# A decoder layer on one core: late context products and a second norm read from the PSUM banks

## The chip, the cores and the metric

The kernel runs on one core of one Trainium2 chip. The metric is the device time of one execution in microseconds (us), the median of several runs.

## The reference, cut to what matters

```python
x = x + L0_attn(layernorm(x))       # a delta-rule scan over 128 steps, 16 heads of 8 x 8 states
x = x + L0_xattn(layernorm(x), ctx) # cross attention, 16 heads of 64, with position terms
x = x + L0_ffn(layernorm(x))        # top-2 of 8 experts and a shared part

# L0_attn, after normed = its own layernorm(x) * ln_g + ln_b and q, k, v, beta = split(normed @ w_qkvb + b_qkvb)
def step(S, inp):
    q_t, k_t, v_t, beta_t = inp
    retrieval = einsum('bhij,bhj->bhi', S, k_t)
    S = S + einsum('bhi,bhj->bhij', beta_t * (v_t - retrieval), k_t)
    return S, einsum('bhij,bhj->bhi', S, q_t)
return x + scan_out @ w_out + b_out
```

x is 8 x 128 x 128 (batch, time, channels), the context 8 x 120 x 128, all float32. The cross attention first norms the rows (mean and variance over the 128 channels), then makes its queries from them. Keys (`hk`), values times the output weight (`hvo`) and position keys (`hr`) depend on the context and on weights alone, so they can be made at any time before they are used.

## The kernel before, in words

Each engine has its own list of instructions, written out by hand; semaphores order them against each other. There are three stretches: the scan, the cross attention and the experts.

**The scan** runs on VectorE (L1114 to L1151), one time step after the other, with 128 (batch, head) pairs on the partitions. It keeps its state in a ring of rows (`hist`). GpSimd multiplies the states with the queries in blocks of up to 16 steps (`products`, L577; `BLOCKS`, L313, says which steps are in which block), TensorE sums the eight products of a block with identity matmuls into a PSUM bank (`outputs`, L1491), and ScalarE copies the sums to `o_s` (`outputs_out`, L813). There are eight blocks, and the last `LAST` = 8 steps (120 to 127) are left over: VectorE multiplies and sums them itself (L1159 and L1162), in half of the buffer `prod`, once TensorE has read the block that was there.

**Beside the scan** TensorE makes the 58 context units (`CTX_UNITS`, L300): 16 of keys, 10 of folded weights and position keys, 32 of values (two matmul passes of 512 columns each, L1439). Unit i goes to bank 2 + i % 3 and is copied out by ScalarE (`ctx_out`, L703), so TensorE is at most three units ahead of ScalarE. Between the units stand the blocks' sums: part m of the units (`CTX_PARTS`, L306), then `outputs(m - 1)`. Behind the last part (five units) and `outputs(6)` comes `outputs(7)`, and only then the output projection of the scan.

**The projection** (L1522 to L1529) is 64 matmuls of 32 rows by 256 columns into four banks (0, 1, 4 and 6), two batch elements in each. It waits for the last copy of ScalarE (`att_ev`) and for VectorE's last steps (`o_tail`). At its end it counts `x2_ps`. The first count also releases SyncE's eight loads of the experts' first weights (`load_up`, L452).

**The second norm** runs on VectorE (L1163 to L1177) for four batch elements at a time: add the projection's banks to `xs` in SBUF, which holds the residual (L1168), take the statistics of each row of `xs` (L976), gather them (L981), variance plus epsilon (L985). GpSimd makes the inverse root (L527), and VectorE writes the normed rows to `qn` (L992). TensorE turns `qn` (`queries`, L1531), ScalarE copies it to `qT` (L837), TensorE projects the first head pair's queries (`hq_project(0)`, L1544), turns the second half of the rows, and VectorE copies the queries out twice (`queries_early`, L1201 and L1203). The first position products (`positions`, L1565) start from there. GpSimd adds a bias row to `xs` (L638) once all of `qn` is there.

From then on TensorE goes through the 16 head pairs in an order that is written out (L1695 to L1733), and through the experts behind them.

Of the kernel before, what the change touches and what calls it, by code (L numbers as in the profile page):

```python
# [8 lines left out]
NC = T // CH  # L9
# [28 lines left out]
def layer(nc, x, ctxT, mask, w_qkvb, w_out, cols, rows, consts, Wq, Wk, WvT, WrT, Wo, head_w, rot_tab,  # L38
# [10 lines left out]
    with ctx:  # L49
# [195 lines left out]
        x2_ps = sem("x2_ps")  # L245
        qn_ready = sem("qn_ready")
# [59 lines left out]
        CTX_PARTS = (7, 14, 22, 30, 38, 46, 53, len(CTX_UNITS))  # L306
# [3 lines left out]
        LAST = 8  # L310


        BLOCKS = [(max(0, 16 * m - 3), min(16 * m + 13, T - LAST)) for m in range(NC)]  # L313
        OUT_BANKS = (0, 1)
# [15 lines left out]
        def x2_rows(g):  # L330

            first, last = X2_BANKS[2 * g], X2_BANKS[2 * g + 1]
            return ps[:, first:last + 1:last - first, 0:2 * C]
# [180 lines left out]
        def _(pool):  # L514
# [118 lines left out]
            products(NC - 2)  # L633
            products(NC - 1)
            for i in range(2):
                inverse_roots(i, i)
            pool.wait_ge(qn_ready, B)
# [61 lines left out]
        def _(act):  # L699
# [3 lines left out]
            def ctx_out(i):  # L703
                kind, a, h = CTX_UNITS[i]
                act.wait_ge(ctxp_ps, i + 1)
                if kind == "k":
                    nc.scalar.activation(hk[:, a, h, :, :],
                                         ps[:, CTX_BANK + i % 3, 0:GB * J].rearrange("p (b j) -> p b j", b=GB),
                                         ACT.Copy).then_inc(ctxp_ev, 1)
                elif kind == "wr":  # L710
                    nc.scalar.activation(Wr_s[:, 4 * h:4 * h + 4, :],
                                         ps[:, CTX_BANK + i % 3, :].rearrange("p (q c) -> p q c", q=4),
                                         ACT.Copy).then_inc(ctxp_ev, 1)
                elif kind == "hr":
                    nc.scalar.activation(hr[:, 2 * h:2 * h + 2, :],
                                         ps[:, CTX_BANK + i % 3, 0:2 * NPOS].rearrange("p (q r) -> p q r", q=2),
                                         ACT.Copy).then_inc(ctxp_ev, 1)
                elif kind == "vo":
                    nc.scalar.activation(VO[:, h, :], ps[:, CTX_BANK + i % 3, :], ACT.Copy).then_inc(ctxp_ev, 1)
                else:  # L720
                    nc.scalar.activation(hvo[:, a, h, :], ps[0:J, CTX_BANK + i % 3, :], ACT.Copy).then_inc(ctxp_ev, 1)  # L721
# [91 lines left out]
            def outputs_out(m):  # L813

                t0, t1 = BLOCKS[m]
                act.wait_ge(att_ps, m + 1)
                nc.scalar.activation(o_s[:, :, t0:t1],
                                     ps[:, OUT_BANKS[m % 2], 0:(t1 - t0) * DH]
                                     .rearrange("p (t i) -> p i t", i=DH), ACT.Copy).then_inc(att_ev, 1)
# [12 lines left out]
            outputs_out(NC - 1)  # L832

# [128 lines left out]
        def _(dve):  # L962
# [193 lines left out]
            dve.wait_ge(att_ps, NC - 1)  # L1156
            last = prod[:, 0, :, :, :].rearrange("p a b c -> p (a b c)")[:, 0:LAST * DH * DH] \
# [17 lines left out]
            aggregate(GB, B)  # L1175
            variance(GB, B)
            normalise(qn, xs, GB, B, 2, qn_ready)  # L1177
# [229 lines left out]
        def _(pe):  # L1407
            def ctx_project(i):
                kind, a, h = CTX_UNITS[i]
                if i >= 3:  # L1410
                    pe.wait_ge(ctxp_ev, i - 2)
                bank = CTX_BANK + i % 3
# [78 lines left out]
            def outputs(m):  # L1491

                t0, t1 = BLOCKS[m]
                n = (t1 - t0) * DH
                if m == 0:
                    pe.wait_ge(kx_ready, 2)
                if m >= 2:
                    pe.wait_ge(att_ev, m - 1)
                pe.wait_ge(prod_ready, m + 1)
                for j in range(DH):  # L1500
                    ins = nc.tensor.matmul(ps[:, OUT_BANKS[m % 2], 0:n], ident[:, :],  # L1501
                                           prod[:, m % 2, j, 0:t1 - t0, :], start=(j == 0), stop=(j == DH - 1))
                ins.then_inc(att_ps, 1)
# [5 lines left out]
            for m in range(NC):  # L1509
                if m == 2:  # L1510
                    pe.wait_ge(ld["Wr"], 16)
                    pe.wait_ge(ld["Wv"], 16)
                    pe.wait_ge(ld["Wo"], 16)
                ctx_part(m)
                if m:
                    outputs(m - 1)
            pe.wait_ge(ctxp_ev, len(CTX_UNITS))
            outputs(NC - 1)
            pe.wait_ge(att_ev, NC)
            pe.wait_ge(o_tail, 1)  # L1520
            pe.wait_ge(ld["wout"], 16 * B)
            for i in range(DH):  # L1522
                for n, bank in enumerate(X2_BANKS):
                    r = 2 * NH * n
                    ins = nc.tensor.matmul(ps[:, bank, 0:2 * C], o_s[r:r + 2 * NH, i, :],
                                           wout_s[r:r + 2 * NH, i, :, :].rearrange("p a c -> p (a c)"),
                                           start=(i == 0), stop=(i == DH - 1))
                    if i == DH - 1:
                        ins.then_inc(x2_ps, 1)  # L1529

# [164 lines left out]
            for s in range(STEPS):  # L1695
                if s in GATES_MADE_AT:
# [20 lines left out]
                if s >= VALUES:  # L1717
                    for k in pair(s - VALUES):
                        values(k)
                if s < NP:  # L1720
# [108 lines left out]
```

## Time and profile before

| | us |
|---|---|
| median of 3 runs | 309.49 (308.87 to 314.24) |
| the profiled execution | 310.54 |
| its span, first to last instruction | 308.7 |
| TensorE busy | 276.3 (90%) |
| VectorE busy | 212.9 (69%) |
| ScalarE busy | 175.0 (57%) |
| GpSimd busy | 190.2 (62%) |
| mean granted TensorE clock | 0.978 of full |

Busy time is that of one execution. The chain of waits on the page gives TensorE 60% of the span and VectorE 26%. A line of the chain is a start, a duration and the group of instructions that held the end up at that time; a line of the timeline has start, duration, engine, line, operation and, in brackets, how long the engine was idle before it and who released it.

### The profile page before, as it was taken

The numbers are of one execution on the slowest core, as the hardware profiler recorded it, in microseconds if no ns is written. First come the engines' busy times: TensorE is split into PE (matmuls) and PEld (weight loads), VectorE is DVE, ScalarE is ACT, GpSimd is POOL, SyncE is SP. The second block draws the span as 40 slices with busy tenths as digits, with TensorE's granted clock in tenths as the row PEclk, the third lists the DMA queues.
The fourth block names the chain that finished last, engine by engine and source line by source line (L and its number), as shares of the span: only waits on it lengthen the run. The fifth ranks groups of instructions, "written<-read, shape, count | busy, mean of one in ns | idle before, by whom it ended". The sixth has DMA issues, their size and how long they took to land.

```text
span 308.7 us, 7265 instructions
## 1 busy us (share of the span) xinstructions
PE 276.3 (90%) x2548; PEld 190.0 (62%) x2548; DVE 212.9 (69%) x866; ACT 175.0 (57%) x515; POOL 190.2 (62%) x208
## 2 busy tenths in 40 slices
PE   2975949899999939978999999998899999999997
PEld 0874415764455825546777777787766348944496
DVE  5579999999999564587566666788575477333411
ACT  3269624568455403469998988887873553233300
POOL 3139898996995023179978877899940399038600
PEclk9999789999999977999999999999999999999999
DMA  7720000000020073787655565566110940194001
GB/s 222 292 71 0 1 1 0 4 0 0 1 68 3 0 200 120 242 264 208 198 151 184 172 204 169 146 191 161 49 37 14 246 118 0 28 266 122 0 2 34
DMA packets 29157, 32.33 MB, mean 105 GB/s; under 512 B 5632, under 2 KB 21312, under 8 KB 29120
## 3 DMA queue, kind: packets, MB, share of 16 engines
q1 hardware_dynamic: 28832, 31.80, 35.3%
q8 instruction: 20, 0.33, 0.5%
q14 instruction: 17, 0.14, 0.2%
q10 hardware_dynamic: 288, 0.07, 0.1%
HBM read 21.40 MB, written 10.45 MB: 103 GB/s over the span
## 4 chain that ended last, share of the span: by engine, by line
PE 60%; DVE 26%; ACT 5%; issue 4%; POOL 4%; DMA 1%; DVEq 0%; POOLq 0%
PE ps L1669 8%; PE ps L1617 7%; PE ps L1652 6%; PE ps L1654 6%; PE ps L1565 6%; DVE ps L1098 5%; PE ps L1544 5%; PE ps L1439 5%; DVE ps L1101 5%; PE ps L1585 5%; DVE ps L1090 4%; PE ps L1605 4%; DVE region L1107 4%; PE ps L1501 2%; PE ps L1463 2%
## 5 line engine op out<-in xcount | busy, mean ns | idle before, releaser
L876 ACT ACTIVATE region<-region,nmax 128x120 f32<-128x120 f32 x128 | 48.9, 384 | 6.1 <-DVE nmax L1193 5.9
L645 POOL TENSOR_TENSOR region<-region,maskadd 128x480 f32<-128x480 f32 x32 | 41.9, 1330 | 13.7 <-DMA region<-rel_rows 13.7
L681 POOL TENSOR_TENSOR region<-region,hvo 128x512 f32<-128x512 f32 x22 | 27.4, 1269 | 15.4 <-DMA hvo<-pw_rows 12.7
L1314 DVE TENSOR_TENSOR region<-hk,ps 128x512 f32<-128x512 f32 x28 | 19.2, 684 | 24.1 <-ACT hk L888 24.1
L1617 PE MATMUL ps<-hvo,region 120*128 120x128 f32 x256 | 33.6, 281 | 1.6 <-DVE region L1216 1.5
L660 POOL TENSOR_TENSOR region<-region,rden 128x480 f32<-128x480 f32 x32 | 32.0, 1000 | 2.5
L888 ACT ACTIVATE hk<-ps 128x512 f32<-128x512 f32 x28 | 16.7, 595 | 29.4 <-PE ps L1654 29.4
L1098 DVE TENSOR_REDUCE ps<-ps 128x8 f32<-128x96 f32 x128 | 33.1, 259 | 0.0
L1617 PEld LDWEIGHTS ps<-hvo,region 120*128 120x128 f32 x256 | 30.7, 191 | 3.9 <-DVE region L1216 2.4
L1101 DVE TENSOR_TENSOR ps<-region,ps 128x80 f32<-128x80 f32 x128 | 30.7, 240 | 0.4 <-POOL region L565 0.3
L857 ACT ACTIVATE region<-ps 128x302 f32<-128x302 f32 x64 | 23.0, 413 | 13.2 <-PE ps L1565 13.2
L1186 DVE TENSOR_TENSOR region<-ps,region 128x480 f32<-128x480 f32 x32 | 20.8, 651 | 13.5 <-PE ps L1585 12.2
L1090 DVE TENSOR_TENSOR ps<-region,ps 128x80 f32<-128x80 f32 x128 | 30.2, 236 | 0.0
L1439 PE MATMUL ps<-region 128*120 128x512 f32 x64 | 28.9, 597 | 1.1 <-ACT hvo L721 1.1
L1652 PE MATMUL ps<-qT,region 128*128 128x512 f32 x56 | 28.8, 596 | 0.0
L1654 PE MATMUL ps<-qT,region 128*128 128x512 f32 x56 | 28.6, 592 | 0.0
L1107 DVE TENSOR_TENSOR region<-region,ps 128x64 f32<-128x64 f32 x129 | 27.6, 214 | 0.7 <-POOL region L586 0.6
L1565 PE MATMUL ps<-hr,region 64*32 64x151 f32 x1024 | 24.2, 299 | 2.5 <-ACT region L857 2.0
L1669 PEld LDWEIGHTS ps<-hk,region 128*128 128x128 f32 x224 | 25.4, 192 | 0.5 <-issue 0.5
L1669 PE MATMUL ps<-hk,region 128*128 128x128 f32 x224 | 25.6, 276 | 0.0
L1216 DVE COPY region<-ps 120x512 f32<-120x512 f32 x26 | 17.9, 688 | 10.4 <-PE ps L1605 10.4
L876 ACT ACTIVATION_READ_ACCUMULATOR region<-region,nmax 128x1 f32 x128 | 24.1, 188 | 0.0
(164 smaller groups left out, 540.8 us busy)
## 6 DMA issues: line engine op xcount, KB each, us to landing
rel_rows<-region SPq DMA_DIRECT2D x32, 302.0 KB, 3.1
region<-rel_rows SPq DMA_DIRECT2D x64, 120.0 KB, 3.0
hvo<-pw_rows SPq DMA_DIRECT2D x8, 256.0 KB, 5.0
region<-in_W SPq DMA_DIRECT2D x2, 512.0 KB, 4.3
hvo<-pw_rows SPq DMA_DIRECT2D x4, 224.0 KB, 4.4
hvo<-pw_rows SPq DMA_DIRECT2D x4, 192.0 KB, 4.2
hvo<-pw_rows SPq DMA_DIRECT2D x4, 160.0 KB, 4.3
xs<-in_x SPq DMA_DIRECT2D x2, 256.0 KB, 3.5
```

Source lines behind the costliest of these rows:

```text
L645: nc.gpsimd.tensor_tensor(rel[:, m % 3, half, :, :].rearrange("p k (j b) -> p k j b", b=2), rel[:, m % 3, half, :, :].rearrange("p k (j b) ...
L876: ins = nc.scalar.activation(pbuf[:, k % 4, b, :], pbuf[:, k % 4, b, :], ACT.Exp, bias=nmax[:, c:c + 1], accum_out=rsum[:, c:c + 1])
L1090: return nc.vector.tensor_tensor(terms[:, :, :, c0:c0 + 5], hist[:, row(t - 3), :, :].rearrange("p i (a f) -> p i a f", a=2), kxp[:, 9 * t ...
L1098: return nc.vector.tensor_reduce(err[:, t % 2, :], terms[:, :, :, c0:c0 + 6], AXY, ALU.add)
L1101: return nc.vector.tensor_tensor(terms[:, :, t % 2, 5:5 + COLS], kb[:, (t // CH) % 2, t % CH, :, :], err[:, t % 2, :].unsqueeze(2).to_broa ...
L1107: return nc.vector.tensor_tensor(hist[:, row(t), :, 0:DH], hist[:, row(t - 1), :, 0:DH], terms[:, :, t % 2, 6:6 + DH], ALU.subtract)
L1439: nc.tensor.matmul(ps[0:J, bank, :], ctxT_s[:, a, :], VO[:, h, :], start=True, stop=True).then_inc(ctxp_ps, 1)
L1565: ins = nc.tensor.matmul(ps[q * IQ:(q + 1) * IQ, full_banks(u)[k], 0:2 * REACH] .rearrange("p (r b) -> p r b", b=2)[:, :, b], hqv[r:r + 64 ...
L1617: ins = nc.tensor.matmul(ps[:, Y_BANK, bl * C:(bl + 1) * C], pT[:, k % 4, bl, :], hvo[:, g * GB + bl, q, place * C:(place + 1) * C], start ...
L1652: nc.tensor.matmul(ps[:, bank, :], W1_s[:, i, :], qT[:, g * GT:(g + 1) * GT], start=True, stop=True)
L1654: nc.tensor.matmul(ps[:, bank + 1, :], W2_s[:, i, :], qT[:, g * GT:(g + 1) * GT], start=True, stop=True).then_inc(up_ps, 1)
L1669: ins = nc.tensor.matmul(ps[:, bank, col:col + C], hid(i)[:, tok], W3_s[:, i, :], start=(i == 0), stop=(i == UNITS - 1))
```

## The change

- **Blocks.** There are nine: six and a seventh as before, then steps 109 to 116 and 117 to 122. `LAST` is 5: VectorE does steps 123 to 127 itself, in the other half of `prod`. The sums of the last two blocks go to banks 4 and 2.
- **Context units.** The parts end at 11, 18, 27, 35, 43, 50, 53 and 55. Unit 55 stands between the sums of the last two blocks, unit 56 (bank 7) behind the projection, and unit 57 (bank 5) behind the first four transposes of `qn`. ScalarE's copies of them move along.
- **Residual.** VectorE no longer adds the banks to `xs`. TensorE adds `xs` to the banks with four identity matmuls of 256 columns: two ahead of the projection (they start its banks 0 and 1), two behind it (they end banks 4 and 6).
- **Second norm.** The statistics and the normed rows are made straight from the banks. The first half's gather and variance come before the second half's statistics; the two additions of 512 columns are gone.
- **Rows back.** ScalarE copies the banks to `xs` (`keep_x2`, four copies of 256 columns), two behind the copy of unit 57, two behind the second copy of `qT`. GpSimd's bias addition waits for these, and so does TensorE before it uses the banks again: for two ahead of the second `positions`, for four at step 1.

```diff
-        CTX_PARTS = (7, 14, 22, 30, 38, 46, 53, len(CTX_UNITS))
+        BESIDE_LAST = 55
+        LATE_BANKS = (7, 5)
+        LATE = len(CTX_UNITS) - len(LATE_BANKS)
+        CTX_PARTS = (11, 18, 27, 35, 43, 50, 53, BESIDE_LAST)
...
-        LAST = 8
-        BLOCKS = [(max(0, 16 * m - 3), min(16 * m + 13, T - LAST)) for m in range(NC)]
-        OUT_BANKS = (0, 1)
+        LAST = 5
+        BLOCKS = [(max(0, 16 * m - 3), 16 * m + 13) for m in range(NC - 1)] + [(109, 117), (117, T - LAST)]
+        NB = len(BLOCKS)
+        OUT_BANKS = (0, 1, 0, 1, 0, 1, 0, 4, 2)
...
+        def x2_row(b):
+            return ps[:, X2_BANKS[b // 2], (b % 2) * C:(b % 2 + 1) * C]
+        def ctx_bank(i):
+            return CTX_BANK + i % 3 if i < LATE else LATE_BANKS[i - LATE]
...   GpSimd
-            products(NC - 2)
-            products(NC - 1)
+            for m in range(NC - 2, NB):
+                products(m)
...
-            pool.wait_ge(qn_ready, B)
+            pool.wait_ge(x2_kept, B // 2)
...   ScalarE
             outputs_out(NC - 1)
+            ctx_out(BESIDE_LAST)
+            outputs_out(NB - 1)
...
+            def keep_x2(g):
+                act.wait_ge(qn_ready, (g + 1) * GB)
+                for n in range(2 * g, 2 * g + 2):
+                    nc.scalar.activation(xs[:, 2 * n:2 * n + 2, :],
+                                         ps[:, X2_BANKS[n], 0:2 * C].rearrange("p (b c) -> p b c", b=2),
+                                         ACT.Copy).then_inc(x2_kept, 1)
...
+            ctx_out(LATE)
             queries_out(0)
+            ctx_out(LATE + 1)
+            keep_x2(0)
             queries_out(1)
+            keep_x2(1)
...   VectorE
-            dve.wait_ge(att_ps, NC - 1)
-            last = prod[:, 0, :, :, :]...
+            dve.wait_ge(att_ps, NB - 1)
+            last = prod[:, NB % 2, :, :, :]...
...
-            dve.wait_ge(base_ready, 1)
-            for g in range(NG):
-                b0, b1 = g * GB, (g + 1) * GB
+            def x2_stats(g):
                 dve.wait_ge(x2_ps, 2 * g + 2)
-                two = xs[:, b0:b1, :].rearrange("p (a b) c -> p a (b c)", a=2)
-                own(nc.vector.tensor_tensor(two, two, x2_rows(g), ALU.add))
-                settle()
-                stats(xs, b0, b1)
-                if g == 0:
-                    aggregate(b0, b1)
-                    variance(b0, b1)
-            normalise(qn, xs, 0, GB, 1, qn_ready)
+                for b in range(g * GB, (g + 1) * GB):
+                    own(nc.vector.bn_stats(st[:, b, :], x2_row(b)))
+            def x2_normalise(g):
+                dve.wait_ge(rs_ready, g + 1)
+                for b in range(g * GB, (g + 1) * GB):
+                    nc.vector.tensor_scalar(qn[:, b, :], x2_row(b), mv[:, b, 0:1], rs[:, b:b + 1],
+                                            ALU.subtract, ALU.mult).then_inc(qn_ready, 1)
+            x2_stats(0)
+            aggregate(0, GB)
+            variance(0, GB)
+            x2_stats(1)
+            x2_normalise(0)
             aggregate(GB, B)
             variance(GB, B)
-            normalise(qn, xs, GB, B, 2, qn_ready)
+            x2_normalise(1)
...   TensorE
+            def residual(n, start):
+                return nc.tensor.matmul(ps[:, X2_BANKS[n], 0:2 * C], ident[:, :],
+                                        xs[:, 2 * n:2 * n + 2, :].rearrange("p b c -> p (b c)"),
+                                        start=start, stop=not start)
-            pe.wait_ge(ctxp_ev, len(CTX_UNITS))
+            pe.wait_ge(ctxp_ev, BESIDE_LAST)
             outputs(NC - 1)
-            pe.wait_ge(att_ev, NC)
+            pe.wait_ge(base_ready, 1)
+            pe.wait_ge(att_ev, NC - 1)
+            for n in range(2):
+                residual(n, True)
+            ctx_project(BESIDE_LAST)
+            outputs(NB - 1)
+            pe.wait_ge(att_ev, NB)
...   the 64 matmuls of the projection: start only for n >= 2, stop and count only for n < 2
+            for n in range(2, 4):
+                residual(n, False).then_inc(x2_ps, 1)
...
+            ctx_project(LATE)
             queries(0)
+            ctx_project(LATE + 1)
             pe.wait_ge(ld["Wq"], 16)
             pe.wait_ge(ld["tail"], 48)
             pe.wait_ge(qT_ready, 1)
             hq_project(0)
+            pe.wait_ge(ctxp_ev, len(CTX_UNITS))
             queries(1)
-            pe.wait_ge(ctxp_ev, len(CTX_UNITS))
...   step 1: wait for x2_kept 4; step 0, ahead of its second positions: wait for x2_kept 2
```

## Rows read from the trace of the kernel before

**Rows 1.** The chain of waits, end of the scan: start us, us, what.

```profile
66.81 0.18 DVE ps L1098
...
72.13 0.18 DVE ps L1098
...
97.08 4.29 PE ps L1439 x10
101.37 3.55 PE ps L1501 x32
...
104.94 0.25 ACT region L817
...
105.24 3.86 PE ps L1525 x64
```

**Rows 2.** The timeline, GpSimd's last blocks and VectorE's last steps.

```profile
89.77 5.29 POOL L586 TENSOR_TENSOR region<-region 128x1024 f32<-128x1024 f32 x2
...
98.77 1.90 POOL L586 TENSOR_TENSOR region<-region 128x704 f32<-128x704 f32 x1 [3.71 <-DVE region L1107]
...
103.26 0.69 DVE L1159 TENSOR_TENSOR region<-region 128x512 f32<-128x512 f32 x1
103.98 0.69 DVE L1162 TENSOR_REDUCE region<-region 128x64 f32<-128x512 f32 x1
```

**Rows 3.** The groups of instructions by shape: count, busy us and mean ns.

```profile
L586 POOL TENSOR_TENSOR region<-region 128x832 f32<-128x832 f32 x1 | 2.2, 2185 | 0.0
...
L857 ACT ACTIVATE region<-ps 128x302 f32<-128x302 f32 x64 | 23.0, 413 | 13.2 <-PE ps L1565 13.2
```

**Rows 4.** The chain of waits, second norm and first queries.

```profile
109.10 0.70 DVE xs L1168
...
109.82 0.88 DVE st L976 x4
...
115.13 2.05 PE ps L1544 x2
...
118.12 1.80 PE ps L1565 x64
119.91 1.06 PE ps L1544 x2
...
124.46 0.75 PE ps L1565 x32
```

**Rows 5.** The timeline, second norm: GpSimd, VectorE, SyncE's first store of rows.

```profile
111.14 0.17 DVE L985 TENSOR_SCALAR var<-mv 128x4 f32<-128x4 f32 x1
...
111.39 1.04 POOL L527 TENSOR_TENSOR rs<-var,neg_half 128x4 f32<-128x4 f32 x1 [10.73 <-DVE var L985]
...
112.73 1.10 DVE L992 TENSOR_SCALAR qn<-xs,mv,rs 128x128 f32<-128x128 f32 x4
...
115.44 1.11 DVE L992 TENSOR_SCALAR qn<-xs,mv,rs 128x128 f32<-128x128 f32 x4 [1.12 <-POOL rs L527]
...
117.22 0.75 DVE L1201 TENSOR_SCALAR region<-ps,small 128x512 f32<-128x512 f32 x1 [0.66 <-PE ps L1544]
...
120.23 5.25 SPq L468 DMA_DIRECT2D rel_rows<-region  x4
```

**Rows 6.** Stretches: length, busy us by engine, then granted clock, DMA share, GB/s.

```profile
40.60:44.20 3.60, 0.00 (x0) 0.00 (x0) 3.60 (x26) 0.43 (x2) 3.27 (x8) 1.00 0.01 2
...
44.20:47.60 3.40, 2.96 (x4) 1.51 (x5) 3.40 (x23) 1.87 (x4) 3.11 (x3) 0.50 0.00 0
...
54.00:58.00 4.00, 2.88 (x15) 2.50 (x16) 4.00 (x28) 2.50 (x6) 3.81 (x2) 1.00 0.00 2
...
109.10:112.40 3.30, 0.00 (x0) 0.00 (x0) 3.16 (x14) 0.00 (x0) 1.01 (x1) 1.00 0.63 177
...
112.50:119.20 6.70, 5.23 (x50) 3.24 (x58) 4.31 (x17) 1.19 (x2) 3.36 (x2) 0.50 0.70 186
...
135.00:308.00 173.00, 166.80 (x1716) 118.76 (x1710) 101.41 (x248) 106.89 (x377) 110.90 (x122) 1.00 0.45 127
```

More of the change, by code:

```diff
@@ L245, in layer @@
         x2_ps = sem("x2_ps")
+        x2_kept = sem("x2_kept")
         qn_ready = sem("qn_ready")
@@ L328, in layer @@
         X2_BANKS = (0, 1, 4, 6)
-        def x2_rows(g):
-            first, last = X2_BANKS[2 * g], X2_BANKS[2 * g + 1]
-            return ps[:, first:last + 1:last - first, 0:2 * C]
+        def x2_row(b):
+            return ps[:, X2_BANKS[b // 2], (b % 2) * C:(b % 2 + 1) * C]
+        def ctx_bank(i):
+            return CTX_BANK + i % 3 if i < LATE else LATE_BANKS[i - LATE]
         FOLDED = [i for i, unit in enumerate(CTX_UNITS) if unit[0] == "vo"][-1] + 1
@@ L707, in ctx_out @@
                     nc.scalar.activation(hk[:, a, h, :, :],
-                                         ps[:, CTX_BANK + i % 3, 0:GB * J].rearrange("p (b j) -> p b j", b=GB),
+                                         ps[:, ctx_bank(i), 0:GB * J].rearrange("p (b j) -> p b j", b=GB),
                                          ACT.Copy).then_inc(ctxp_ev, 1)
@@ L711, in ctx_out @@
                     nc.scalar.activation(Wr_s[:, 4 * h:4 * h + 4, :],
-                                         ps[:, CTX_BANK + i % 3, :].rearrange("p (q c) -> p q c", q=4),
+                                         ps[:, ctx_bank(i), :].rearrange("p (q c) -> p q c", q=4),
                                          ACT.Copy).then_inc(ctxp_ev, 1)
@@ L715, in ctx_out @@
                     nc.scalar.activation(hr[:, 2 * h:2 * h + 2, :],
-                                         ps[:, CTX_BANK + i % 3, 0:2 * NPOS].rearrange("p (q r) -> p q r", q=2),
+                                         ps[:, ctx_bank(i), 0:2 * NPOS].rearrange("p (q r) -> p q r", q=2),
                                          ACT.Copy).then_inc(ctxp_ev, 1)
                 elif kind == "vo":
-                    nc.scalar.activation(VO[:, h, :], ps[:, CTX_BANK + i % 3, :], ACT.Copy).then_inc(ctxp_ev, 1)
+                    nc.scalar.activation(VO[:, h, :], ps[:, ctx_bank(i), :], ACT.Copy).then_inc(ctxp_ev, 1)
                 else:
-                    nc.scalar.activation(hvo[:, a, h, :], ps[0:J, CTX_BANK + i % 3, :], ACT.Copy).then_inc(ctxp_ev, 1)
+                    nc.scalar.activation(hvo[:, a, h, :], ps[0:J, ctx_bank(i), :], ACT.Copy).then_inc(ctxp_ev, 1)
             def ctx_part_out(part):
@@ L817, in outputs_out @@
                 nc.scalar.activation(o_s[:, :, t0:t1],
-                                     ps[:, OUT_BANKS[m % 2], 0:(t1 - t0) * DH]
+                                     ps[:, OUT_BANKS[m], 0:(t1 - t0) * DH]
                                      .rearrange("p (t i) -> p i t", i=DH), ACT.Copy).then_inc(att_ev, 1)
@@ L1155, in _ @@
             t0 = T - LAST
-            dve.wait_ge(att_ps, NC - 1)
-            last = prod[:, 0, :, :, :].rearrange("p a b c -> p (a b c)")[:, 0:LAST * DH * DH] \
+            dve.wait_ge(att_ps, NB - 1)
+            last = prod[:, NB % 2, :, :, :].rearrange("p a b c -> p (a b c)")[:, 0:LAST * DH * DH] \
                 .rearrange("p (t i j) -> p t i j", t=LAST, i=DH)
@@ L1409, in ctx_project @@
                 kind, a, h = CTX_UNITS[i]
-                if i >= 3:
+                if 3 <= i < LATE:
                     pe.wait_ge(ctxp_ev, i - 2)
-                bank = CTX_BANK + i % 3
+                bank = ctx_bank(i)
                 if kind == "k":
@@ L1496, in outputs @@
                     pe.wait_ge(kx_ready, 2)
-                if m >= 2:
+                if 2 <= m < NC - 1:
                     pe.wait_ge(att_ev, m - 1)
@@ L1500, in outputs @@
                 for j in range(DH):
-                    ins = nc.tensor.matmul(ps[:, OUT_BANKS[m % 2], 0:n], ident[:, :],
+                    ins = nc.tensor.matmul(ps[:, OUT_BANKS[m], 0:n], ident[:, :],
                                            prod[:, m % 2, j, 0:t1 - t0, :], start=(j == 0), stop=(j == DH - 1))
@@ L1509, in _ @@
             for m in range(NC):
+                if m == 1:
+                    pe.wait_ge(ld["Wr"], 16)
                 if m == 2:
-                    pe.wait_ge(ld["Wr"], 16)
                     pe.wait_ge(ld["Wv"], 16)
@@ L1526, in _ @@
                                            wout_s[r:r + 2 * NH, i, :, :].rearrange("p a c -> p (a c)"),
-                                           start=(i == 0), stop=(i == DH - 1))
-                    if i == DH - 1:
+                                           start=(n >= 2 and i == 0), stop=(n < 2 and i == DH - 1))
+                    if n < 2 and i == DH - 1:
                         ins.then_inc(x2_ps, 1)
+            for n in range(2, 4):
+                residual(n, False).then_inc(x2_ps, 1)
             def queries(g):
@@ L1692, in _ @@
             hq_project(0)
+            pe.wait_ge(ctxp_ev, len(CTX_UNITS))
             queries(1)
-            pe.wait_ge(ctxp_ev, len(CTX_UNITS))
             for s in range(STEPS):
+                if s == 1:
+                    pe.wait_ge(x2_kept, B // 2)
                 if s in GATES_MADE_AT:
@@ L1719, in _ @@
                         values(k)
+                if s == 0:
+                    pe.wait_ge(x2_kept, GB // 2)
                 if s < NP:
```

## The prediction, on record before the result

> **What bounds the kernel now.** I read the chain of waits first, then the timeline around the places where it changes engine, then a table of stretches. The reader is to see three things. From 135 us on TensorE is busy 166.80 of 173.00 us at full clock [rows 6]: whatever starts that stretch earlier ends it earlier, by the same amount. Up to the scan's end the chain is VectorE's, one step each 0.59 us (66.81 to 72.13 are nine steps) [rows 1]. Between the two lies what the change touches. There TensorE's own list is the last to end by a little: five context units (4.29) and two blocks' sums (3.55) run to 104.92, ScalarE's copy to 105.19, while VectorE's last steps end at 103.98 + 0.69 = 104.67 [rows 1, 2]. Then 3.86 us of projection, and behind it 8.1 us (109.10 to 117.22) of norm, inverse roots, transposes and queries [rows 1, 4, 5], in which TensorE idles long enough to lose half its clock: 0.50 from 112.5 to 119.2 [rows 6].
>
> **The scan itself** does not move. Its recurrence, ring and the value copies that feed it are the same. The larger first parts (11, 18, 27 units) use time in which TensorE stood idle, 40.60 to 44.20 [rows 6], and ScalarE has 9.5 us (16 steps) of slack at each value copy. If that cover were gone, each late us would stop the scan for one; I price it at 0.
>
> **To the projection's start.** GpSimd's block of steps 109 to 119 started at 98.77, released by VectorE [rows 2]. The new one ends three steps earlier (-1.77), starts at 97.0 and is 512 columns. 832 cost 2.19 and 704 cost 1.90 [rows 2, 3], 2.3 ns a column, so 1.45: ready at 98.45. The last one (six steps, 384 columns, 1.16) waits for step 122: 98.77 + 3 x 0.59 = 100.55, ready at 101.7. TensorE ahead of them: three of the five units of its last part are gone; its earlier blocks are held by GpSimd, whose two long ones end at 89.77 + 5.29 = 95.06 [rows 2]. So `outputs(6)` runs from about 96.0 to 97.8, and then:
> - sums of the first small block 98.5 to 100.3. A block costs 3.55 / 2 = 1.78 [rows 1]; I give a small one the same (between a fall with its columns, 0.8, and no fall; the last block was small too, 88 columns, and the pair shows no saving).
> - two residual products. A 512-column pass is 0.43 (4.29 / 10) [rows 1], so two passes of 256 are 0.43 each: 101.15.
> - unit 55, 0.86: 102.0. It hides the wait for the last block, ready at 101.7.
> - the last sums, 1.78: 103.8, and ScalarE's copy 0.25 [rows 1]: 104.1.
>
> VectorE's last steps are 320 columns for 512, about 0.47 for 0.69 each [rows 2] (0.43 by proportion, 0.69 if nothing shrinks): 103.26 + 0.94 + 0.05 = 104.25. The scan's end now sets the start, TensorE being 0.15 ahead. Projection at 104.3 for 105.24: **-0.95**, with -0.5 to -1.1 as bounds (tail at full price; none).
>
> **The norm.** Projection end 108.15. Then four steps.
> - The 512-column addition ahead of the first statistics goes: -0.72 (109.10 to 109.82) [rows 4].
> - First statistics to variance, 109.82 to 111.14, and on to the usable root at 111.39 + 1.04 = 112.43 stay (2.61). The first normed row came at 112.73, 0.30 later, because the second addition and statistics stood in front of it on VectorE [rows 5]. Without the addition (0.7) they end before the root: -0.25. So it starts 2.65 behind the projection instead of 3.64: 110.8.
> - From there to the second half's start is 2.71 (112.73 to 115.44) [rows 5], VectorE and GpSimd alone: unchanged.
> - Reading from the banks. The addition with a bank operand cost 0.70, the product without one 0.69 [rows 2, 4]: no surcharge seen. The queries' copy from a bank costs 0.75 for 512 columns, and the four normed rows 1.10 for 128 each from SBUF [rows 5]; 0.75 less 384 columns at 1.04 ns is 0.35 a row against 0.275. So 0 to +0.3 for each group of four; I take +0.2 for each, +0.4 in all, nearer the row that reads a bank. Statistics: 0 to the same +0.3, taken at 0.
>
> There is a rule of the Trainium skill that speaks against this (VectorE: DVE Perf Modes, "Why PSUM operands drop a tier" and its table of cycles per operation): float32 with one source loses its double rate when the source is a bank, and each bank read has 62 cycles more of fixed cost. By it, as my estimate, each normed row is 0.13 us dearer and each row of statistics 0.065. That is a rival below.
>
> - The queries' first copy on VectorE started at 117.22, held by `hq_project(0)`, 115.13 + 2.05, at half clock [rows 4, 5]. Now TensorE has: first transposes done at about 112.4, unit 57 to 113.25, `hq_project(0)` (1.06 at full clock, as at 119.91 [rows 4]) to 114.3. VectorE is later: 110.8 + 2.7 + 0.2 + 1.1 + 0.2 = 115.0. So 117.22 becomes 115.0: **-2.2**, the -0.95 included.
> - The two first `positions` took 1.80 at half clock; at full they take 0.75 a piece [rows 4]: **-0.3**.
>
> **What is added at no cost, and its cover.** Two residual products behind the projection (0.86, to 109.0): the second half's statistics want them only at 109.7. Unit 56 (to 109.9): TensorE would idle until 111.2. Unit 57 (0.86) delays `hq_project(0)`, which has 0.7 to spare, at full clock only. ScalarE: copies of units 55 to 57 (0.6 each) and four copies of 256 columns (at most 0.41 [rows 3]): the last ends at about 116.7, as its first copy of position products comes up; 0.2 us could show there, no more. GpSimd's bias addition (2.36) goes from 116.6 to 116.8, its next work comes at 130. SyncE: eight weight loads start 0.95 earlier, the first store of rows moves from 120.23 [rows 5] to about 117.7. The loads filled the DMA queues 0.70 to 119.2 on average [rows 6] and end at about 116, so the store finds them free, if barely.
>
> **Sum.** -2.2 - 0.3 = -2.5 against 310.54, the profiled execution: 308.0. That execution is 1.05 above the median of the three runs, so on the scale of the median 309.49 it is **307.0**.
>
> **Rivals.**
> - *The clock falls all the same, at once* (0.15). With 1.3 us idle ahead of the first normed row and single transposes between, TensorE is busy some 2.6 of 5.7 us (109.9 to 115.7). It kept the clock at 2.88 of 4.00, and had lost it after 3.6 and 3.3 us of nothing [rows 6]; 46% lies between. Then unit 57 takes 1.7 and `hq_project(0)` 2.05, VectorE starts at 116.2, the positions stay at 1.80: 310.54 - 1.0, or 308.5.
> - *It falls late, and the slow phase lies in dense work* (0.10, the other side). Half clock lasted 6.7 us before, mostly over waits. If it falls at 114 to 115, behind the same thin stretch, it covers up to 6.7 us in which TensorE is the bound, and costs half: 3.3. Net +0.8 or so: 310.3. It is slower than before once more than 5.0 us of slow phase lie behind 115.7.
> - *Bank reads are dear* (0.12). By bounds from rows +0.3 for each of four groups, three of them on the path: 0.5 more than taken, 307.5. By the rule in the paragraph on it, 0.9 more, 307.9.
> - *TensorE's list still ends last* (0.10): if a small block waits longer for GpSimd or unit 55 is in the way by 0.5, the projection starts at 104.8: 307.5.
> - *More comes than that* (0.08): the thin context parts keep the clock high and ScalarE's list clear early on: 306.
> - *It is not worth anything after 135* (0.05), if a round trip of the stored rows and not TensorE paces the first steps: 309.5.
>
> The forecast itself has 0.40, own range 306.2 to 307.6. **Range** 305.5 to 310.0: it holds all but the far half of the late clock fall and a disturbed median. A measurement of this kernel tells about 2% (6.2 us) from no change; every case is inside it. Faster by more 0.04, slower by more 0.03, within 0.93.
>
> **What would show it.** Right: projection at 104.3; first statistics directly behind it; granted clock 1.00 from 109 to 120; first copy of queries near 115.0. Wrong: clock 0.50 anywhere in 110 to 122; a bank-read row of statistics above 0.33 us; a second-half normed row started by something other than the root; or TensorE's gaps grown behind 120.

## The result and the profile after

The changed kernel took **307.32 us** (median of 10 runs, 305.92 to 308.79); the kernel before took 309.6 beside it (10 runs, 308.87 to 314.24). The ratio is **0.9927 [0.991, 0.9945]**: 2.3 us less, against 2.5 forecast. The same file run again, beside other runs of the kernel before, gave 307.26 and 0.9932 [0.9911, 0.9953]. The profiled execution took 308.09 (span 306.3) for 310.54 (span 308.7). The medians, and not this pair, are the measure of the gain.

First the page of the kernel after: busy time of each engine, and the granted clock of TensorE in 40 slices of 7.7 us.

```profile
PE 278.0 (91%) x2572; PEld 190.5 (62%) x2572; DVE 211.6 (69%) x864; ACT 176.2 (58%) x520; POOL 190.9 (62%) x209
PEclk9998699999999999999999999999999999999999
```

Behind the fifth slice (38.5 us) there is none below 9: the norm, at 107 to 117 us, no longer costs clock. Next its chain of waits, from the last sums to the first score sums (start, duration, engine, output, line, count).

```profile
97.63 1.97 PE ps L1529 x16
99.60 0.92 PE ps L1548 x4
100.52 0.86 PE ps L1467 x2
101.38 1.73 PE ps L1529 x16
...
103.13 0.22 ACT region L824
...
103.39 3.77 PE ps L1566 x62
...
107.19 0.90 DVE st L1189 x4
...
108.78 1.05 POOL rs L534
...
109.85 1.36 DVE qn L1195 x4
...
111.78 1.02 POOL rs L534
112.82 1.37 DVE qn L1195 x4
114.19 0.67 DVE region L1229
...
123.28 4.37 DMA region<-rel_rows
127.78 2.60 POOL region L652 x2
130.47 0.67 DVE region L1214
```

The statistics (L1189) stand directly behind the projection (L1566), and the way through both halves of the norm is VectorE and GpSimd alone, as in [rows 5]. The first copy of the queries (L1229) follows the second half's normed rows directly: TensorE is no longer waited for there. New at the bottom is the fetch of stored rows, 4.37 us from issue to landing; in the profile before, the masks waited for that fetch too, but the first score sums did not wait for the masks.

VectorE's two last steps of the scan, in the timeline of the kernel after (start, busy, line, operation, tile, count):

```profile
102.26 0.49 DVE L1180 TENSOR_TENSOR region<-region 128x320 f32<-128x320 f32 x1
102.79 0.49 DVE L1183 TENSOR_REDUCE region<-region 128x40 f32<-128x320 f32 x1
```

They start 1.00 earlier than in [rows 2], and that is not the change. About 0.7 of it has passed before the scan's first step (20.6 us for 21.3), in code that did not change; and in the other profiles of this study the same instruction starts anywhere from 101.3 to 103.75, whichever edit it has. So absolute times mislead here by up to a microsecond or two. I measured every milestone of every run **from that instruction**:

| from VectorE's last steps, us | before | forecast | after | e1 | e2 | e3 | e6 | e8 | e9 | e5 | e7 |
|---|---|---|---|---|---|---|---|---|---|---|---|
| projection starts | 1.98 | 1.04 | 1.13 | 1.98 | 1.12 | 2.47 | 1.15 | 1.15 | 1.11 | 1.98 | 1.16 |
| first normed row | 9.47 | 7.5 | 7.59 | 9.47 | 10.27 | 8.93 | 7.61 | 8.64 | 8.61 | 9.47 | 7.61 |
| second half's | 12.18 | 10.4 | 10.56 | 12.19 | 12.98 | 11.91 | 10.59 | 11.35 | 11.59 | 12.19 | 10.59 |
| queries' first copy | 13.96 | 11.7 | 11.85 | 13.22 | 14.70 | 13.19 | 12.22 | 13.56 | 13.62 | 13.96 | 11.87 |
| `hq_project(1)` | 16.58 | 14.1 | 13.85 | 15.31 | 16.71 | 15.76 | 14.31 | 15.57 | 15.62 | 16.19 | 13.87 |
| first masks start | 26.80 | – | 25.52 | 27.67 | 28.63 | 27.66 | 26.00 | 26.02 | 27.46 | 25.20 | 22.37 |
| first score sums | 29.65 | – | 28.21 | 30.39 | 31.33 | 30.36 | 28.71 | 28.73 | 30.17 | 29.26 | 26.95 |
| span ends | 205.44 | 202.9 | 204.04 | 206.55 | 207.18 | 206.20 | 204.52 | 204.57 | 206.00 | 205.46 | 202.70 |

`hq_project(1)` is the projection of the second head pair's queries; the first score sums, like every row but the last, are given by their start. The forecast's column is its own times less 103.26, the start in [rows 2]. Down to `hq_project(1)` it holds within 0.25 us, and the gain there is 2.73. At the end only 1.40 of it is left. That the two profiled executions differ by 2.45 all the same comes from the 1.00 of head start.

One event behind the queries differs from execution to execution. The first fetch is four transfers. Three of them land within 3.1 us in each of the 13 profiles. The fourth landed in 2.8 to 3.2 us in six (before, e4, e5, e7, e8, e10) and in 4.2 to 5.1 in seven (after, its repeat, e1, e2, e3, e6, e9). The rows of the table from the masks on hold this, up to 2.3 us of it, besides the edit, except in e5 and e7, which issue the fetch earlier.

### The profile page after: what moved, and what is told of

Same layout as the page of the kernel before. It is cut to its first block, busy times and chain, and to the rows that moved or that the text cites. A ratio compares the mean times of both kernels' runs of the same rounds, so it can differ in the third digit from the quotient of the medians.

```text
span 306.3 us, 7320 instructions
## 1 busy us (share of the span) xinstructions
PE 278.0 (91%) x2572; PEld 190.5 (62%) x2572; DVE 211.6 (69%) x864; ACT 176.2 (58%) x520; POOL 190.9 (62%) x209
## 4 chain that ended last, share of the span: by engine, by line
PE 51%; DVE 26%; POOL 9%; ACT 6%; issue 4%; DMA 3%; SPq 1%; DVEq 0%; POOLq 0%
PE ps L1712 8%; PE ps L1660 7%; PE ps L1695 6%; PE ps L1697 6%; DVE ps L1119 5%; PE ps L1608 4%; DVE ps L1122 4%; DVE ps L1111 4%; PE ps L1648 4%; PE ps L1628 4%; DVE region L1128 4%; PE ps L1587 3%; ACT region L885 2%; PE ps L1467 2%; DVE region L1214 2%
## 5 line engine op out<-in xcount | busy, mean ns | idle before, releaser
L1467 PE MATMUL ps<-region 128*120 128x512 f32 x64 | 29.8, 598 | 1.5 <-ACT hvo L728 1.3
L728 ACT ACTIVATE hvo<-ps 120x512 f32<-120x512 f32 x32 | 18.5, 597 | 12.0 <-PE ps L1467 12.0
L1244 DVE COPY region<-ps 120x512 f32<-120x512 f32 x26 | 17.9, 688 | 10.4 <-PE ps L1648 10.4
```

What stands on the lines that cost most here:

```text
L1467: nc.tensor.matmul(ps[0:J, bank, :], ctxT_s[:, a, :], VO[:, h, :], start=True, stop=True).then_inc(ctxp_ps, 1)
```

## The experiments

Each kernel below was timed beside the kernel before, in three sets (e1, e3, e4, e6; the repeat, e2, e5, e7; e8, e9, e10). A ratio compares a kernel with its own set and need not be that of the two medians. The only work that e1 and e8 add are products whose results nobody reads; no kernel leaves anything out.

**Repeat.** The changed kernel once more.

> The changed kernel once more, beside the others of this set on one chip, to compare with them directly. Ratio to before 0.993; from the start of VectorE's last scan steps, projection 1.1 later, first position products 12.6 later, first masked rows 25 to 26 later by the run's transfers.

Measured: 307.26, and every milestone within 0.2 us of the table's (projection 1.15, `hq_project(1)` 13.86, end 203.94). What hangs on milestones is therefore good to about 0.1 us up to the queries. Behind them it is as good only where the fetch lands alike, as in these two (4.4 and 4.2 us).

**e1: the kernel before, its clock kept up** by products in the wait ahead of the queries.

```diff
+        pe.wait_ge(ld["Wq"], 16)
+        for _ in range(4):
+            nc.tensor.matmul(ps[:, 7, :], ident[:, :], Wq_s[:, 0:BANK], start=True, stop=True)
         queries(0)
-            pe.wait_ge(ld["Wq"], 16)
```

> The kernel before, with four extra products of 512 columns (3.4 us of TensorE work whose result nobody reads) between the projection and the first transposes of the second norm, where TensorE idled 4.1 us. If the clock is a real term of the gain, the granted clock stays 1.00 there, hq_project(0) takes 1.06 for 2.05 us and the first position products 1.5 for 1.8: about 0.9 us faster than before (ratio 0.997), the projection and the norm unmoved. If the clock is worth nothing here (rival: VectorE and GpSimd pace that stretch anyway), the ratio is 1.000. If the stored rows' round trip swallows it, the position products start 0.9 earlier and the score stage does not.

Measured: 308.92 for 309.72, ratio 0.9979 [0.9957, 1.0002]. Its table of stretches (PE, PEld, DVE, ACT, POOL busy with counts, then clock, DMA share, GB/s) has the clock at 1.00 where [rows 6] have 0.50:

```profile
109.60:113.50 3.90, 3.50 (x8) 1.23 (x7) 3.76 (x17) 0.00 (x0) 1.04 (x1) 1.00 0.73 190
113.50:117.90 4.40, 3.09 (x15) 1.47 (x17) 3.24 (x15) 1.02 (x2) 1.77 (x2) 1.00 0.90 245
```

The queries' first copy comes 0.74 earlier and `hq_project(1)` 1.27. So the clock alone is worth about 0.8 us of the median (0 to 1.3 by the interval), at the edge of what these runs resolve; it does not explain 2.3. In this profile, of the slowest of the 12 executions (312.06), the gain is swallowed, the third of the expected outcomes: the first masks start 0.87 later than before, behind this link of the chain, the fetch's fourth transfer:

```profile
126.21 5.08 DMA region<-rel_rows
```

**e2: the late tail with the old norm.** Blocks, `LAST` and the late context units as after; addition, statistics and normed rows as before; no residual products, no copies back.

```diff
-            x2_stats(0)
...
-            x2_normalise(0)
+            for g in range(NG):
...
+                own(nc.vector.tensor_tensor(two, two, x2_rows(g), ALU.add))
+                settle()
+                stats(xs, b0, b1)
...   TensorE
-            for n in range(2):
-                residual(n, True)
...
-            for n in range(2, 4):
-                residual(n, False).then_inc(x2_ps, 1)
```

> The changed kernel with the second norm as before: VectorE adds the banks to xs, statistics and normed rows from xs, no residual products, no copies back. Blocks, five last steps and the three late units stay. By the shorter-path theory the projection starts 0.85 earlier than before and the first normed row comes 3.64 behind its end as before; TensorE idles 2.8 us for 4.1, so the clock may be kept or not: 0.9 to 1.8 us faster than before (ratio 0.997 to 0.994). If the norm's new form were needed for any gain (rival: the late units delay the first transposes), 1.000.

Measured: 310.14 for 309.62, ratio **1.0015** [0.9997, 1.0033]: not faster, though its projection starts 0.86 earlier. TensorE's timeline around it (the bracket is the idle time ahead and what ended it; a block's eight sums are sixteen matmuls in the trace):

```profile
97.60 1.97 PE L1526 MATMUL ps<-region,ident 128*128 128x64 f32 x16 [0.46 <-POOL region L598]
99.40 1.07 PE L1464 MATMUL ps<-region 128*120 128x512 f32 x2
100.75 1.99 PE L1526 MATMUL ps<-region,ident 128*128 128x48 f32 x16 [0.27 <-POOL region L598]
103.34 5.42 PE L1561 MATMUL ps<-region 32*128 32x256 f32 x64 [0.61 <-ACT region L829]
```

and two stretches of the same kernel, ahead of the projection and within it:

```profile
97.60:103.30 5.70, 4.86 (x34) 3.90 (x34) 5.43 (x32) 1.34 (x4) 1.11 (x1) 1.00 0.00 0
103.30:108.80 5.50, 5.46 (x65) 5.16 (x66) 0.00 (x0) 1.19 (x2) 0.00 (x0) 0.69 0.01 3
```

The projection takes 5.42 for 3.73 before (both by the timeline), because the clock drops from 1.00 to a mean of 0.69, between its two levels of 1.00 and 0.50, **inside** it, in work without a gap. What lay ahead was narrow sums (64 and 48 columns to a matmul): a wait of 0.46, then TensorE busy 4.86 of 5.70 us with waits of 0.27 and 0.61 between. This profile is of the slowest of e2's 12 executions (311.2). I had looked for a fall of the clock in the norm only; it threatened here too, and in the full change the two residual products of 256 columns stand in just this place. The Trainium skill (TensorE: Matmul & The Clock Gate, "HAM oscillation — how this bites in real kernels") tells of a kernel whose short idles between groups of matmuls send the clock back and forth; this trace agrees in so far as the clock falls once behind 1.34 us of idle in three short waits, in float32 and with narrower products than that kernel's.

**e8: e2 with two such products put back**, 256 columns of `xs` into banks that the projection overwrites.

```diff
+            for n in range(2):
+                nc.tensor.matmul(ps[:, X2_BANKS[n], 0:2 * C], ident[:, :],
+                                 xs[:, 2 * n:2 * n + 2, :]..., start=True, stop=True)
             ctx_project(BESIDE_LAST)
```

> The kernel of the run before with blocks, last steps and late units but the old norm, plus two products of identity and xs, 256 columns each, where the changed kernel has its first two residual products; nothing reads them and the projection starts its banks anew. In that run the clock fell to 0.50 inside the projection, which took 5.5 us for 3.86. If it fell because TensorE had only sums of 64 and 48 columns and gaps before it, these two products keep it at 1.00, the projection takes 3.8 us again, and the kernel is 1.0 to 1.5 us faster than before (ratio 0.996). If the fall was chance, ratio and clock are as in that run (1.0015). If the old norm itself was at fault (rival), the projection is whole and the ratio still 1.001.

Measured: **308.34**, ratio 0.9969 [0.9952, 0.9986], 1.8 us less than e2 by the medians and 1.4 by the ratios, with more work. The projection in e8's timeline:

```profile
104.58 3.73 PE L1564 MATMUL ps<-region 32*128 32x256 f32 x64 [0.30 <-ACT region L829]
```

and its stretches, ahead of the projection, within it, and in the norm:

```profile
98.80:104.50 5.70, 5.46 (x38) 4.76 (x38) 5.44 (x32) 1.02 (x3) 1.10 (x1) 1.00 0.01 3
104.50:108.40 3.90, 3.82 (x65) 3.34 (x66) 0.00 (x0) 1.51 (x3) 0.00 (x0) 1.00 0.02 4
112.40:117.80 5.40, 4.94 (x13) 2.19 (x13) 3.14 (x14) 1.57 (x3) 2.83 (x2) 0.68 0.72 194
```

The projection is back at 3.73 and full clock; the norm behind it still loses the clock (0.68), as before. So about half of the 2.3 us (1.0 by the ratio, with 0.4 to 1.5 as its interval, 1.15 by the medians) is the late tail, once its clock is held, and the rest the new norm.

**e9: all four residual products behind the projection**, none ahead.

```diff
-            for n in range(2):
-                residual(n, True)
...
-                                           start=(n >= 2 and i == 0), stop=(n < 2 and i == DH - 1))
-                    if n < 2 and i == DH - 1:
-                        ins.then_inc(x2_ps, 1)
+                                           start=(i == 0), stop=False)
-            for n in range(2, 4):
+            for n in range(4):
```

> The changed kernel with all four residual products behind the projection. By the clock explanation the work of 64 and 48 column sums ahead of the projection is thin again, the clock falls in it in most runs and it takes 5.5 us for 3.8; the first statistics also wait 0.4 for two products more: about 2 us slower than the changed kernel (ratio to before 1.000). If only the added wait counts, 0.4 slower (0.9945).

Measured: 310.46, ratio 1.0027 [0.9998, 1.0056]: 3.1 us more than the full change, which has the same products in another order. Its profiled execution shows one part, an end 1.96 later than in the kernel after. The statistics wait 1.0 longer (0.4 was expected), and the clock goes in the norm. First its timeline, then the stretch:

```profile
102.41 3.74 PE L1564 MATMUL ps<-region 32*128 32x256 f32 x64 [0.61 <-ACT region L824]
112.96 1.91 PE L1583 MATMUL ps<-qT,Wq_s 128*128 128x512 f32 x2
```

```profile
111.90:117.00 5.10, 4.88 (x73) 2.46 (x71) 2.78 (x6) 3.00 (x9) 1.18 (x2) 0.68 0.59 158
```

Here the projection kept its clock (3.74) over the same 0.61 of waiting. But that run, at a mean clock of 0.989, was among the faster of the 12: those at 0.989 took 308.6 to 309.0, those at 0.972 to 0.983 took 309.5 to 312.4. e2 has the same split (its one run at 0.989 took 308.0, eleven at 0.978 to 0.983 took 309.4 to 311.2). That the slower runs of e9 lose the clock in the projection is likely by that, and not shown: I have one trace of it.

**e3: the new norm on the old tail** (eight blocks, `LAST` 8, no late units).

```diff
-        CTX_PARTS = (11, 18, 27, 35, 43, 50, 53, BESIDE_LAST)
+        CTX_PARTS = (7, 14, 22, 30, 38, 46, 53, len(CTX_UNITS))
-        LAST = 5
+        LAST = 8
```

> The new second norm alone: residual products on TensorE, statistics and normed rows from the banks, rows copied back by ScalarE; blocks, last steps and context units as in the kernel before. TensorE's list ends last before the projection, so the two residual products ahead of it should show: projection 0.9 later. The norm is shorter by 1.0 from the projection's end to the first normed row, less 0.2 for bank reads. By the shorter-path theory: about 0.3 us faster than before (ratio 0.999), up to 1.0 if the clock happens to be kept. If the norm were the whole gain: 2.3 faster (0.993).

Measured: 309.68 for 309.72, ratio **1.0002** [0.9979, 1.0024]. Two rows of TensorE in e3's timeline, then a stretch of its norm:

```profile
104.08 1.06 PE L1542 MATMUL ps<-xs,ident 128*128 128x256 f32 x4
105.07 3.74 PE L1558 MATMUL ps<-region 32*128 32x256 f32 x64
```

```profile
112.00:118.20 6.20, 5.42 (x74) 3.09 (x74) 4.03 (x14) 2.55 (x7) 1.36 (x2) 0.72 0.79 211
```

With TensorE's list the last to end, the residual products are a delay: the projection starts 0.49 later than before. Without the late units the clock falls in the norm (0.72). Of the 0.8 still gained at `hq_project(1)` nothing is left at the masks, where the fetch lands late (4.6 us, masks at 27.66 for 26.80). The median hides a split: six of the 12 runs took 308.2 to 309.1 and six 310.2 to 311.2, and the profile is of the slower six. A fetch that lands 1.5 us later in some executions would make such a split; no trace of the faster six shows whether it does.

**e6: the full change without late units** (all 58 ahead of the projection: 56 alone in the last part, 57 between the last two blocks' sums, the others in the parts before).

```diff
-        BESIDE_LAST = 55
-        LATE_BANKS = (7, 5)
-        CTX_PARTS = (11, 18, 27, 35, 43, 50, 53, BESIDE_LAST)
+        BESIDE_LAST = 57
+        LATE_BANKS = ()
+        CTX_PARTS = (11, 18, 27, 35, 43, 52, 56, BESIDE_LAST)
...
-        OUT_BANKS = (0, 1, 0, 1, 0, 1, 0, 4, 2)
+        OUT_BANKS = (0, 1, 0, 1, 0, 1, 0, 4, 3)
```

> The changed kernel, but all 58 context units ahead of the projection: units 53 to 56 moved into the gaps in which TensorE waited for GpSimd's blocks, unit 57 between the last sums, nothing behind the projection. By the clock theory the projection starts where it does in the changed kernel, TensorE then idles 3.2 us for 1.3, the clock falls to 0.50, and 1.0 of the 2.3 us is lost: ratio 0.996. If the late units only move work about, the ratio stays 0.993. If they cost something (rival: unit 57 delays the first queries), it is below 0.993.

Measured: 309.2, ratio 0.9975 [0.9955, 0.9994], 1.9 us more than the full change by the medians and 1.4 by the ratios, with the same number of products. Its stretches:

```profile
108.30:111.30 3.00, 1.03 (x4) 0.57 (x4) 2.54 (x14) 0.00 (x0) 1.04 (x1) 1.00 0.58 160
111.30:116.40 5.10, 4.17 (x10) 1.94 (x10) 3.67 (x15) 1.15 (x3) 1.01 (x1) 0.69 1.00 262
```

TensorE does 1.03 us in three, and then the clock goes. In the kernel after, the same places read:

```profile
109.10:110.30 1.20, 0.00 (x0) 0.00 (x0) 0.84 (x4) 0.58 (x1) 0.71 (x1) 1.00 1.12 327
110.30:114.90 4.60, 4.26 (x12) 1.62 (x12) 3.44 (x14) 2.04 (x5) 1.01 (x1) 1.00 1.08 278
```

Units 56 and 57 leave it only 1.2 us idle. The profiled execution of e6 lost no more than 0.46 at `hq_project(1)` and 0.48 at the end; the medians say more than this one trace. It is the only one of the 12 with a mean clock of 0.989; the other eleven have 0.972 to 0.983, so they lost more clock, and where is not shown.

**Where the rest went: e4, e5, e7, e10.** SyncE stores the rows of position scores two halves to a block and fetches the skewed rows of the block before behind the second store. These kernels issue the fetch one store earlier for the first three blocks: e4 and e7 (one file, run in two sets) on the change, e5 on the kernel before. e10, on the change, does it for all sixteen.

```diff
+        EARLY_FETCHES = 3
...
-                if u % HALVES and u > HALVES:
-                    fetch_skewed(u // HALVES - 1)
+                m = u // HALVES - 1
+                if m >= 0 and u % HALVES == (0 if m < EARLY_FETCHES else 1):
+                    fetch_skewed(m)
```

> The changed kernel with the first three fetches of skewed rows issued one store earlier on SyncE (fetch 0 behind the third store for the fourth). In the changed kernel the first position products were 3.7 us earlier than before but the first masked rows only 2.3 us, with the fetch on the chain. If the stored rows' round trip took the difference, the first masked rows come 1 to 1.5 us earlier and the kernel is about 1 us faster than the changed one (ratio to before 0.990). If TensorE paces the stage anyway, 0.993. If the later stores are delayed by it, above 0.993.

> The kernel before with the first three fetches one store earlier. In it the first masked rows end 0.25 us ahead of the first scores, so an earlier fetch should gain next to nothing: ratio 1.000 (0.9985 to 1.001). If the stored rows' round trip paced the kernel before as well (rival), as much is gained here as in the changed kernel, 0.997.

> The changed kernel with three early fetches again, beside the changed kernel itself on one chip. If the stored rows' round trip takes part of the change's gain, it is 0.6 to 1.0 us faster than the changed kernel (ratio to before 0.990 for 0.993) and its runs lie closer together; if not, both have one ratio.

> The changed kernel with every fetch of skewed rows one store earlier on SyncE, not the first three alone. If only the start of the score stage hangs on the transfers, 0.990 to 0.991 as with three. If later fetches were late too, below 0.990. If the moved fetches hold up later stores (rival), above 0.991.

Measured: e4 306.47 (0.9901 [0.9878, 0.9924]), e7 306.43 (0.9907 [0.988, 0.9934]), e10 306.51 (0.9899 [0.9882, 0.9915]); e5 309.62 (**1.0006** [0.999, 1.0021]). The same edit is worth 0.8 to 0.9 us behind the change and nothing on the kernel before. The timelines tell why. In the kernel before, the first masks end at 130.06 + 2.60 = 132.66 and the first score sums start at 132.91, with no wait named:

```profile
130.06 2.60 POOL L645 TENSOR_TENSOR region<-region,maskadd 128x480 f32<-128x480 f32 x2 [11.06 <-DMA region<-rel_rows]
132.91 0.65 DVE L1186 TENSOR_TENSOR region<-ps,region 128x480 f32<-128x480 f32 x1
```

The kernel after, in which VectorE's first score sums wait for GpSimd's masks and these for the fetch:

```profile
127.78 2.59 POOL L652 TENSOR_TENSOR region<-region,maskadd 128x480 f32<-128x480 f32 x2 [9.59 <-DMA region<-rel_rows]
130.47 0.66 DVE L1214 TENSOR_TENSOR region<-ps,region 128x480 f32<-128x480 f32 x1 [1.21 <-POOL region L652]
```

and e7:

```profile
124.07 2.61 POOL L654 TENSOR_TENSOR region<-region,maskadd 128x480 f32<-128x480 f32 x2 [6.42 <-DMA region<-rel_rows]
128.65 0.65 DVE L1216 TENSOR_TENSOR region<-ps,region 128x480 f32<-128x480 f32 x1
```

In e7 the masks are done 2.0 us before the sums, which no longer name GpSimd. Its first score sums stand at 26.95 and its end at 202.70: 2.70 and 2.74 ahead of the kernel before, the 2.7 of `hq_project(1)` in full. e4 and e10 have 26.94 and 26.93. In e5 the first score sums stand 0.39 earlier than before and the end does not: by the third block's the lead is gone, so on the kernel before the edit costs nothing and gains nothing. The early fetch on the change is the best version of this study, and beats both kernels.

## Why the prediction was right, and what in it was not

**Projection at 104.3 (−0.95).** Right: −0.85, 1.13 behind VectorE's last steps for 1.04. Those steps took 0.49 each for 0.47, the narrow sums 1.97 and 1.73 for 1.78, the residual pair 0.92 and unit 55 0.86 for 0.86. TensorE's list and VectorE's tail ended together nearly as worked out, at 103.35 and 103.28: TensorE's is last by 0.07, where it was to be 0.15 ahead. The step costs nothing only because the residual pair stands there: e2 has the same start and hands it back in the projection. The prediction priced that pair as 0.86 of load, not as what keeps the clock.

**The norm.** Right. First normed row to projection 6.46 for 6.5 forecast (7.49 before), the second half 2.97 later for 2.9. The bank reads cost 1.36 a group for 1.10, +0.26 where I took +0.2: 0.065 us a row. The four statistics cost 0.90 in the chain for 0.88 in [rows 4], where I had taken nothing. By the rule of the Trainium skill (VectorE: DVE Perf Modes, "Why PSUM operands drop a tier" and its table of cycles) a normed row would have been 0.13 us dearer and a row of statistics 0.065, as an estimate. The trace shows half of the one and next to nothing of the other, and the measurement decides. First copy of the queries at 11.85 for 11.7.

**The clock through the norm.** Right: 1.00 in every stretch from 103.4 on. What I had listed as added at no cost is what kept the clock: e6 shows it of units 56 and 57, e9 of the order of the residual products.

**The first positions, −0.3.** A little too small: from the queries' copy to `hq_project(1)` it is 2.00 for 2.62, −0.62. e1, whose clock is full as well, has 2.09.

**"Whatever starts that stretch earlier ends it earlier, by the same amount."** This is the step that failed, in the profile of the change. The sentence took TensorE's share behind 135 [rows 6] for proof that TensorE sets the pace from 120 on. Between lies a round trip: store, fetch, mask, score sums. In the kernel before, the masks of the first rows were done 0.25 us ahead of the sums, a cover that I had not looked up. The fetch was issued earlier by the whole gain (its first transfer 5.8 us behind the start of `hq_project(1)` in both profiles), so that cover held as long as the landing took no more than 0.25 longer. Its fourth transfer took 4.4 us for 2.9. The landings of the four transfers and the stretch behind the issue of the last, before and then after:

```profile
DMA to landing us min/median/max: 2.8/2.9/3.0
127.00:130.00 3.00, 2.89 (x71) 1.66 (x71) 1.76 (x4) 1.77 (x5) 0.00 (x0) 1.00 0.98 279
DMA to landing us min/median/max: 2.6/2.9/4.4
123.30:126.30 3.00, 2.92 (x71) 1.69 (x71) 1.76 (x4) 1.81 (x6) 0.00 (x0) 1.00 0.99 291
```

So 1.3 us of 2.73 went to the fetch. It is the rival that I gave 0.05, true in part: in this profile it takes half of the gain, not all, and e7 shows it by taking that half back. Why the fourth transfer lands late in some executions is open. The load of the queues does not tell the two cases apart: the DMA share was 0.98 before and 0.99 after, and 0.95 to 1.01 over the same three us in all 13 profiles. Nor is it the change alone, since e1 has it (5.1) on the kernel before and e8 (3.2) lacks it. The four profiles with an earlier fetch (e4, e5, e7, e10) all have the short landing, of the nine others two.

**Why the number still came out.** −2.5 forecast, −2.3 measured, 307.0 for 307.32. By the milestones of the profiled pair the change itself is worth 1.4; the medians say 2.3, with an interval of 1.7 to 2.8. The 0.9 between them is open. The pair sets the short landing (before) against the long one (after); in e4, e7 and e10, whose early fetch leaves 1.4 to 2.0 us to spare, the end is 2.6 to 2.7 ahead. If the unprofiled runs of the change had now one landing and now the other, their median gain would lie between 1.4 and 2.7, as it does, and that e5 gains nothing speaks for the short landing in most runs of the kernel before; no trace shows either. The mean clock tells little: 0.967 to 0.978 for the runs of the kernel before, 0.983 to 0.994 for those of the change, 0.978 and 0.989 in the profiled pair, both the commonest value. That the median hit the forecast so closely is partly luck: the positions gained 0.3 more than forecast, the bank reads cost 0.06 a group more than was taken, and the last step, that all of it reaches the end, holds only when the fetch lands early.

**The two halves are not additive.** Neither the tail (e2, 1.0015) nor the norm (e3, 1.0002, with its split) gains by its median; together they give 0.993. The norm's residual pair holds the tail's clock, the tail frees the time on TensorE in which the pair is free, and the tail's late units hold the clock in the norm.

## What to carry to other kernels

When a stage becomes shorter, look up the slack at its next joins (here 0.25 us between mask and score sums) and how much the transfer that ends there varies from execution to execution (here 2.8 to 5.1 us), before passing the gain on whole; issuing it earlier may cost nothing. Work that is free for an idle TensorE may be worth more than its place on the list: put wide products between narrow, waiting ones ahead of a dense stretch. And compare traces from a common event rather than from zero: here 1.0 of 2.45 us was there before VectorE's last steps, most of it before the scan's first.

## What I had not expected of the hardware

- The clock fell inside a dense projection (5.42 us in e2, where the kernel after takes 3.73), behind a stretch in which TensorE was busy 4.86 of 5.70 us with mostly narrow sums; two products of 256 columns ahead of it (e8), 1.08 us of work in the timeline, brought 1.4 to 1.8 us back.
- The sixteen identity matmuls of a block took 1.73 to 1.99 us with 48 or 64 columns and 1.78 with 128 (3.55 for two blocks) [rows 1]: a narrower tail saved TensorE nothing.
- A float32 row of 128 read from a bank costs VectorE 0.065 us more as a normed row, and 0.005 as statistics.
- Of four transfers of one fetch from DRAM, issued one behind the other, three landed within 3.1 us in every profile and the fourth in 2.8 to 3.2 or in 4.2 to 5.1, with the queues equally busy.
